# Local attention: queries stay unnormalised until the exponential, and inverse norms come from a power on GpSimd

**Trace summary.** One profiled execution on the slowest core, in us unless ns is written; L12 is line 12 of the kernel. 1 busy time (PEld: TensorE's weight loads), 2 busy tenths in 40 slices (PEclk: granted clock), 3 DMA queues, 4 the chain that ended last, 5 costly groups with the idle time before them and its releaser, 6 DMA issues.

```text
span 695.6 us, 9216 instructions
## 1 busy us (share of the span) xinstructions
PE 554.7 (80%) x3586; PEld 357.9 (51%) x3586; DVE 407.8 (59%) x925; ACT 258.3 (37%) x552; POOL 145.8 (21%) x155
## 2 busy tenths in 40 slices
PE   5997957267697999996895675999767675999858
PEld 3635545237354466664543232777634242677734
DVE  5768967776576554455755699234332699223333
ACT  2352443232253322221354253355533254335531
POOL 4702132212101000001203478000012477000010
PEclk9997555687899799998898597589989597559989
DMA  9200000000000000003200004000000004000000
GB/s 325 103 1 1 0 1 0 1 0 1 0 1 1 1 0 1 0 1 146 78 1 0 0 1 101 8 1 2 2 0 0 0 1 94 15 1 2 2 0 30
DMA packets 6030, 16.12 MB, mean 23 GB/s; under 512 B 2012, under 2 KB 3122, under 8 KB 5219
## 3 DMA queue, kind: packets, MB, share of 16 engines
q1 hardware_dynamic: 5986, 15.53, 7.0%
HBM read 11.28 MB, written 0.52 MB: 17 GB/s over the span
## 4 chain that ended last, share of the span: by engine, by line
PE 60%; DVE 28%; ACT 6%; issue 3%; POOL 1%; DMA 1%; POOLq 0%; SPq 0%; DVEq 0%; ACTq 0%
PE bank L1516 6%; DVE rotBbuf L1709 5%; PE bank L1315 4%; PE bank L1306 4%; PE bank L1317 4%; PE bank L577 4%; PE bank L1779 3%; PE bank L1466 3%; PE bank L1545 3%; PE bank L1532 3%; PE bank L529 2%; PE bank L1562 2%; PE bank L537 2%; PE bank L587 2%; DVE ss L1684 2%
## 5 line engine op out<-in xcount | busy, mean ns | idle before, releaser
L386 POOL TENSOR_TENSOR rstd<-veps,neg_half 128x4 f32<-128x4 f32 x20 | 20.8, 1040 | 372.5 <-DVE veps L351 372.5
L1466 PE MATMUL bank<-late_buf,yT 128*128 128x512 f32 x96 | 58.8, 757 | 16.6 <-ACT yT L1588 9.5
L1439 POOL TENSOR_TENSOR rotAbuf<-qnbuf,wdT_buf 128x512 f32<-128x512 f32 x32 | 53.0, 1677 | 29.7 <-DVE qnbuf L1696 17.7
L1516 PE MATMUL bank<-kbuf,qbuf 64*64 64x128 f32 x512 | 47.2, 340 | 0.0
L1489 PE MATMUL bank<-w_keys,rotAbuf 128*128 128x128 f32 x128 | 23.1, 335 | 29.1 <-DVE rotAbuf L1718 29.0
L1388 DVE SCALAR_TENSOR_TENSOR big<-bank,w_mb,big 128x512 f32<-128x512 f32 x32 | 24.0, 751 | 36.4 <-ACT big L1336 36.4
L1516 PEld LDWEIGHTS bank<-kbuf,qbuf 64*64 64x64 f32 x512 | 37.3, 171 | 13.6 <-issue 13.6
L1336 ACT ACTIVATE big<-bank,w_mb 128x512 f32<-128x512 f32 x32 | 22.0, 687 | 59.6 <-PE bank L1317 59.6
L1466 PEld LDWEIGHTS bank<-late_buf,yT 128*128 128x128 f32 x96 | 21.0, 236 | 41.0 <-issue 19.3
L1737 DVE RECIPROCAL rec<-bank 128x4 f32<-128x4 f32 x32 | 5.8, 182 | 60.9 <-PE bank L1562 60.9
L1489 PEld LDWEIGHTS bank<-w_keys,rotAbuf 128*128 128x128 f32 x128 | 17.9, 171 | 44.4 <-DVE rotAbuf L1718 43.0
(11 more groups left out here) (289 smaller groups left out, 1202.1 us busy)
## 6 DMA issues: line engine op xcount, KB each, us to landing
late_buf<-in_mL SPq DMA_DIRECT2D x3, 1024.0 KB
big<-big SPq DMA_DIRECT2D x4, 520.0 KB, 5.7
big<-big SPq DMA_DIRECT2D x4, 390.0 KB, 3.7
late_buf<-in_lLqkv SPq DMA_DIRECT2D x1, 1536.0 KB, 6.3
w_keys<-in_keys SPq DMA_DIRECT2D x1, 979.5 KB
w_query<-in_query SPq DMA_DIRECT2D x1, 768.0 KB, 6.3
late_buf<-in_lLw SPq DMA_DIRECT2D x1, 682.0 KB, 8.6
X<-in_x SPq DMA_DIRECT2D x2, 256.0 KB, 5.0
```

Of the source, the lines that this page charges most:

```text
L1439: gp.tensor_tensor(rotA[b][:, a, :, :], qn[b][:, a, :, :], tabC[:, t, a:a + 1, :].to_broadcast([P, LH, LD]), ALU.mult)\
L1466: ins = te.matmul(bank[b][j][:, :], yT[b][:, t * P:(t + 1) * P], W["lLqkv"][:, l, j * LHD:(j + 1) * LHD], start=True, stop=True)
L1516: ins = te.matmul(bank[b][f][w * WIN:(w + 1) * WIN, c * P:(c + 1) * P], qrT[b][r, c, at:at + WIN], krT[b][r, c, at:at + P], start=False, s ...
```

**Timings so far.**

| what | value |
|---|---|
| time, median of 3 runs | 696.33 us (693.7 to 698.76) |
| profiled execution, its own time | 697.46 us |
| its span in the profile | 695.6 us |
| granted TensorE clock, mean | 0.838 |
| busy: PE, DVE, ACT, POOL | 554.7, 407.8, 258.3, 145.8 us |
| window 386 to 436 us (preparation, layer 0) | PE 31.87, DVE 45.51, ACT 19.97, POOL 36.96 us busy, clock 0.77 |
| window 436 to 495 us (attention, layer 0) | PE 57.38, DVE 20.17, ACT 31.19, POOL 0.19 us busy, clock 0.82 |
| window 556 to 602 us (around the preparation, layer 1) | PE 33.65, DVE 36.41, ACT 21.22, POOL 29.35 us busy, clock 0.76 |

**Computes.**

```python
q, k, v = jnp.split(shift_token(x) @ wqkv, 3, axis=-1)      # to heads
q = q / jnp.clip(jnp.linalg.norm(q, axis=-1, keepdims=True), 1e-12) * qs
k = k / jnp.clip(jnp.linalg.norm(k, axis=-1, keepdims=True), 1e-12) * ksc
q, k = q * cos * scale + rotate_half(q) * sin * scale, k * cos / scale + rotate_half(k) * sin / scale
# each window of 64 queries (times 8) sees its own keys and those of the window before
sim = jnp.einsum('bhwid,bhwjd->bhwij', bq, bk)              # masked
out = jnp.einsum('bhwij,bhwjd->bhwid', jax.nn.softmax(sim, axis=-1), bv)
x = x + out @ wo
```

**Modification.** The normalised copy of k is made as before, by VectorE out of PSUM. The copy of q is made without its norm, by ScalarE. The inverse norm of q is kept for each tile, and goes into the scale of the exponential; the bias of it, the negated maximum, is multiplied by it (`nmx`). The inverse norms of both are computed by GpSimd, as a maximum and a power of -0.5, for unit u+2 between the two products of the rotation of unit u and the sum of k's rotation of unit u; those of units 0 and 1 come first. ScalarE's square root and VectorE's maximum and reciprocal are gone. The sine product of q's rotation reads q from PSUM, in four operations a unit for q and k together in place of two.

```diff
@@ -213,8 +213,8 @@
 
         krT = [t[:, :].rearrange("p (a s) -> p a s", a=NPAIR) for t in kbuf]
         ss = two("ss", [P, 2, LH])
-        ssc = two("ssc", [P, 2, LH])
-        rs = two("rs", [P, 2, LH])
+        nmx = two("nmx", [P, LH])
+        rs = two("rs", [P, NT, 2, LH])
         rotA = [t[:, :].rearrange("p (a h d) -> p a h d", a=2, h=LH) for t in rotAbuf]
         rotB = [t[:, :].rearrange("p (a h d) -> p a h d", a=2, h=LH) for t in rotBbuf]
         qn = [t[:, :].rearrange("p (a h d) -> p a h d", a=2, h=LH) for t in qnbuf]
@@ -1429,18 +1429,33 @@
                                        W["lqsr"][:, l, a:a + 1, :].to_broadcast([P, NT, LD]), ALU.mult)
             ins.then_inc(tab_ready, 1)
             pool.wait_ge(tab_ready, l + 1)
+
+            def inverse_norms(u):
+                t, b = divmod(u, B)
+                pool.wait_ge(ss_ready[b], NT * l + t + 1)
+                gp.tensor_scalar(ss[b][:, :, :], ss[b][:, :, :], 1e-24, None, ALU.max).then_inc(norm_sb[b], 1)
+                pool.wait_ge(norm_sb[b], 2 * (NT * l + t) + 1)
+                gp.tensor_tensor(rs[b][:, t, :, :], ss[b][:, :, :],
+                                 neg_half[:, :].rearrange("p (a h) -> p a h", a=2), ALU.pow).then_inc(norm_sb[b], 1)
+
+            for u in range(B):
+                inverse_norms(u)
             for u in range(B * NT):
                 t, b = divmod(u, B)
                 n = NT * l + t
-                pool.wait_ge(qn_ready[b], n + 1)
+                pool.wait_ge(sq_sb[b], n + 1)
                 if n:
                     pool.wait_ge(qkT_psum[b], n)
                 for a in range(2):
+                    if a:
+                        pool.wait_ge(qn_ready[b], n + 1)
                     gp.tensor_tensor(rotA[b][:, a, :, :], qn[b][:, a, :, :],
                                      tabC[:, t, a:a + 1, :].to_broadcast([P, LH, LD]), ALU.mult)\
                         .then_inc(rot_ready[b], 1)
+                if u + 2 < B * NT:
+                    inverse_norms(u + 2)
                 pool.wait_ge(rot_ready[b], 2 * n + 2)
-                pool.wait_ge(rotB_ready[b], n + 1)
+                pool.wait_ge(rotB_ready[b], 2 * n + 2)
                 gp.tensor_tensor(rotA[b][:, 1, :, :], rotA[b][:, 1, :, :], rotB[b][:, 1, :, :], ALU.add)\
                     .then_inc(kr_ready[b], 1)
 
@@ -1474,6 +1489,7 @@
                 project(u, (0, 1))
                 project(u, (2,))
             pe.wait_ge(qn_ready[0], NT * l + 1)
+            pe.wait_ge(sq_sb[0], NT * l + 1)
             project(2, (0, 1))
             for u in range(B * NT):
                 t, b = divmod(u, B)
@@ -1492,6 +1508,7 @@
                 if u + 3 < B * NT:
                     t1, b1 = divmod(u + 1, B)
                     pe.wait_ge(qn_ready[b1], NT * l + t1 + 1)
+                    pe.wait_ge(sq_sb[b1], NT * l + t1 + 1)
                     project(u + 3, (0, 1))
                 if u + 2 < B * NT:
                     pe.wait_ge(qkT_sb[b], n + 1)
@@ -1594,8 +1611,11 @@
                 if t:
                     act.wait_ge(ss_ready[b], n)
                 for a in range(2):
-                    ins = sc.activation(prT[b][:, a * LHD:(a + 1) * LHD], bank[b][a][:, :], ACT.Square)
-                ins.then_inc(sq_sb[b], 1)
+                    sc.activation(prT[b][:, a * LHD:(a + 1) * LHD], bank[b][a][:, :], ACT.Square)
+                if t:
+                    act.wait_ge(rot_ready[b], 2 * n - 1)
+                sc.activation(qn[b][:, 0, :, :], bank[b][0][:, :].rearrange("p (h d) -> p h d", d=LD), ACT.Copy)\
+                    .then_inc(sq_sb[b], 1)
 
             def values(u):
                 t, b = divmod(u, B)
@@ -1609,15 +1629,9 @@
                 sc.activation(Vn[b][:, t, :, 0:LD], bank[b][2][:, :].rearrange("p (h d) -> p h d", d=LD),
                               ACT.Copy).then_inc(v_sb[b], 1)
 
-            def norms(u):
-                t, b = divmod(u, B)
-                act.wait_ge(ss_ready[b], NT * l + t + 1)
-                sc.activation(ssc[b][:, :, :], ss[b][:, :, :], ACT.Sqrt).then_inc(norm_sb[b], 1)
-
             for u in range(2):
                 turned(u)
                 squares(u)
-                norms(u)
                 values(u)
             squares(2)
             for u in range(B * NT):
@@ -1629,8 +1643,6 @@
                 sc.activation(krT[b][:, :, WIN + t * P:WIN + (t + 1) * P],
                               bank[b][2][:, :].rearrange("p (c q) -> p c q", c=NPAIR), ACT.Copy)\
                     .then_inc(qkT_sb[b], 1)
-                if u + 2 < B * NT:
-                    norms(u + 2)
                 if u + 3 < B * NT:
                     squares(u + 3)
                 if u + 2 < B * NT:
@@ -1640,9 +1652,9 @@
                 t, f, b = UNITS[u]
                 act.wait_ge(sub_sb[b], 2 * (NT * l + t) + f + 1)
                 for c in range(FH):
-                    at = f * FH + c
+                    at, h = f * FH + c, 2 * c + f
                     ins = sc.activation(Pn[b][f][:, c * P:(c + 1) * P], bank[b][f][:, c * P:(c + 1) * P], ACT.Exp,
-                                        bias=mx[b][:, at:at + 1])
+                                        bias=nmx[b][:, at:at + 1], scale=rs[b][:, t, 0, h:h + 1])
                 ins.then_inc(p_sb[b], 1)
 
             def turned_copy(u):
@@ -1680,41 +1692,52 @@
                 n = NT * l + t
                 dve.wait_ge(sq_sb[b], n + 1)
                 if t:
-                    dve.wait_ge(norm_sb[b], n)
+                    dve.wait_ge(norm_sb[b], 2 * n)
                 v.tensor_reduce(ss[b][:, :, :], prT[b][:, 0:2 * LHD].rearrange("p (a h d) -> p a h d", a=2, h=LH),
                                 AX.X, ALU.add).then_inc(ss_ready[b], 1)
+
+            def rotate(u, a):
+                t, b = divmod(u, B)
+                n = NT * l + t
+
+                if a:
+                    dve.wait_ge(qn_ready[b], n + 1)
+                    if t:
+                        dve.wait_ge(kr_ready[b], n)
+                else:
+                    dve.wait_ge(qkv_psum[b], n + 1)
+                    if t:
+                        dve.wait_ge(qr_ready[b], n)
+                src = qn[b][:, 1, :, :] if a else bank[b][0][:, :].rearrange("p (h d) -> p h d", d=LD)
+                for h in range(2):
+                    ins = v.tensor_tensor(rotB[b][:, a, :, h * H2:(h + 1) * H2], src[:, :, (1 - h) * H2:(2 - h) * H2],
+                                          tabS[:, t, a, h * H2:(h + 1) * H2].rearrange("p (u d) -> p u d", u=1)
+                                          .to_broadcast([P, LH, H2]), ALU.mult)
+                ins.then_inc(rotB_ready[b], 1)
 
             def normalise(u):
                 t, b = divmod(u, B)
                 n = NT * l + t
-                dve.wait_ge(norm_sb[b], n + 1)
-                link(dve, v.tensor_scalar(rs[b][:, :, :], ssc[b][:, :, :], 1e-12, None, ALU.max))
-                link(dve, v.reciprocal(rs[b][:, :, :], rs[b][:, :, :]))
+                dve.wait_ge(norm_sb[b], 2 * n + 2)
                 if t:
                     dve.wait_ge(rot_ready[b], 2 * n)
-                for a in range(2):
-                    ins = v.tensor_tensor(qn[b][:, a, :, :], bank[b][a][:, :].rearrange("p (h d) -> p h d", d=LD),
-                                          spread(rs[b][:, a, :], LD), ALU.mult)
-                ins.then_inc(qn_ready[b], 1)
-
+                v.tensor_tensor(qn[b][:, 1, :, :], bank[b][1][:, :].rearrange("p (h d) -> p h d", d=LD),
+                                spread(rs[b][:, t, 1, :], LD), ALU.mult).then_inc(qn_ready[b], 1)
+
+            dve.wait_ge(tab_ready, l + 1)
             square_sums(0)
+            rotate(0, 0)
             square_sums(1)
             normalise(0)
-            dve.wait_ge(tab_ready, l + 1)
             for u in range(B * NT):
                 t, b = divmod(u, B)
                 n = NT * l + t
-                dve.wait_ge(qn_ready[b], n + 1)
-                for h in range(2):
-                    ins = v.tensor_tensor(rotB[b][:, :, :, h * H2:(h + 1) * H2],
-                                          qn[b][:, :, :, (1 - h) * H2:(2 - h) * H2],
-                                          tabS[:, t, :, h * H2:(h + 1) * H2].rearrange("p a (u d) -> p a u d", u=1)
-                                          .to_broadcast([P, 2, LH, H2]), ALU.mult)
-                ins.then_inc(rotB_ready[b], 1)
+                rotate(u, 1)
                 if u + 1 < B * NT:
+                    rotate(u + 1, 0)
                     normalise(u + 1)
                 dve.wait_ge(rot_ready[b], 2 * n + 1)
-                dve.wait_ge(rotB_ready[b], n + 1)
+                dve.wait_ge(rotB_ready[b], 2 * n + 1)
                 v.tensor_tensor(rotA[b][:, 0, :, :], rotA[b][:, 0, :, :], rotB[b][:, 0, :, :], ALU.add)\
                     .then_inc(qr_ready[b], 1)
                 if u + 2 < B * NT:
@@ -1727,8 +1750,11 @@
                 dve.wait_ge(s_psum[b], XS + m + 1)
                 if t:
```

(7 more changed lines are left out.)

**Forecast.** The prediction took a loop of waits across engines in each layer's preparation as the bound: at 10 us a turn, 21 to 24 us a layer, about 42 us for two, so 738 us, with 715 to 757 us 8 times in 10.

**Effect.** New time over old: 1.0921, so slower.

The changed kernel takes 761.11 us (759.59 to 761.44) where the kernel before takes 697.09 us: a ratio of 1.0921, 95% interval 1.0876 to 1.0966. The direction was forecast rightly, but the time is over the end of the range, 757 us. Of the kernels timed further down, one has a run in a slower state, the fourth of the one that takes 678.71 us (697.26 us at a mean granted clock of 0.836, the others at 0.864 to 0.866), and its ratio goes by the other three.

A forecast was written before the change was run, and what follows sets the result against it.

The forecast's parts named there:

- VectorE sets the pace: Layer preparation: VectorE's sums of squares start 5.69 us apart; were it still the pace, some 15 us won.
- the power's place closes the loop: Preparation: power ahead of k's sum on GpSimd makes a turn 8.1 to 10.5 us in place of 5.69.
- The power of 16 columns: GpSimd's inverse norms in preparation: estimated 3 us, or about 1.1 if most of it is fixed.
- The first k sum: Start of each layer's preparation, the first turn before the loop closes: adds about 3 to 5 us.
- The last two units: End of each layer's preparation, paced by GpSimd's products and sum: give back about 3 us.
- The turn itself: Preparation, one k sum to the next: 7.0 us plus the power, 8.1 to 10.5, about five a layer.
- a little: Preparation: the low clock that waiting TensorE may get in some turns adds a little; no size given.
- The sum: Whole kernel: 21 to 24 us a layer at 10 us a turn, two layers about 42 us, 738 us.
- the scaled maximum hides behind TensorE: Attention proper: the scaled maximum on VectorE is hidden by TensorE; no size given.
- The rival: GpSimd in preparation, tested by moving the power behind k's sum: kernel stays at or over 750 us; no chance given.

The follow-up runs named there:

- the queries' part alone: Against the kernel before: queries unnormalised and scaled exponential as in the changed kernel, but ScalarE's root and VectorE's maximum and reciprocal put back; 678.71 us, ratio 0.9758.

**Why the direction was right and the size too small.**

The cause of the slowdown is a loop of waits that the change closes in the preparation of each local attention layer. GpSimd computes the inverse norms of unit u+3 ahead of k's sum of unit u+1. Those inverse norms need the projection of u+3, which TensorE issues only after the transposes of k of unit u, which need k's sum of unit u. So the sums of k follow each other 11.5 to 12.1 us apart where the kernel before did a unit in 5.69, though in the 94 us of layer 0's preparation no engine is busy for more than 60. With GpSimd's order alone changed, the inverse norms behind k's sum, the kernel took 27.5 us more than the kernel before in place of 64.0, and the two preparations were 42.8 us shorter; this shows the order to be the main cause. With the power (2.93 us) replaced in its place by a product of 0.22 us, which leaves the inverse norms out, the kernel was still 28.8 us slower than before, in its one run: without any power the loop still turns in 8.1 to 9.4 us.

Point by point:

- That VectorE sets the pace before, 5.69 us a unit, and that relieving it could win some 15 us over 16 units: right in kind. With the queries' part alone, the root and the reciprocal left where they were, VectorE's step fell to 4.98 us and the preparations to 57.2 and 54.2 from 62.3 and 60.7 us, 11.6 us less. The kernel took 2.4% less than before, but most of what goes beyond the 11.6 us lies in attention stages at a higher granted clock (1.00 for 0.84 in layer 0). The power on GpSimd, and its place in the order, turned this gain into the loss.
- That the power's place closes the loop, and which links it has: right, link by link in the timeline.
- The power of 16 columns: forecast 3 us, measured 2.93. The working behind it, a quarter-microsecond of start and the rest of the 1.04 us for 4 columns growing with the columns, gives 3.4; that the rounder 3 fitted is luck. From the two sizes I estimate 0.16 us a column and 0.41 at the start.
- The first k sum, forecast 3 to 5 us later: 23.5 us after the first projection in place of 19.7, 3.8 later, in layer 1 3.2. The last two units, forecast to give back 3 us: 10.4 in place of 14.1 us, 3.6 back, in layer 1 3.5.
- The turn itself: this is the step that failed. The forecast took k's transposes at 0.55 and the two projected blocks at 1.83 us from rows where TensorE ran at the high clock, and gave the low clock that a waiting TensorE may get only "a little". In the turns TensorE waits 4.7 to 6.3 us for k's sum, and then runs these links, in the turn that starts at 414.48 us, in 1.12 and 3.45 us at a granted clock of 0.50, which is 1.2 GHz. That is 2.2 us more than the forecast's terms. In some turns the clock rises during the projection and the excess is smaller: the ten turns took 119.3 us, where the forecast, at 10 us a turn, had 100. Those 19 us are most of the miss of 23.
- The sum: the forecast gave 21 to 24 us a layer and then 42 us for two, the low end of its own terms, so 738 us. With the measured turns, 738 and 19 make 757. The other 4 us are as many as those by which layer 0's projections began later, 378.85 in place of 374.81. They are no part of the loop: TensorE's busy time up to there was 303.88 in place of 299.93 us for the same instructions, and in the five other kernels that work began at 376.2 to 381.6 us. Why is not shown.
- That this is the clock, and that it comes from the waiting, was tested by giving TensorE 40 more transposes a step to do while it waits. The turn fell to 9.98 us, the granted clock of the five turns in layer 0 rose from 0.70 to 1.00, and the kernel came out 52.0 us over the kernel before in place of 64.0, although it did more work. A low clock that belongs to the stage or to the chip's heat would not have gone with the wait. Nine of ten turns went so; one, at 11.67 us, had the low clock for part of its projection after a wait of 1.95 us, for which nothing here gives the reason. With 20 more, which left waits of about 4 us, the kernel was 65.1 us over the kernel before: no gain. The wait and the clock may hold each other up, as a slower projection makes the turn and with it the wait longer; this is argued from the links, not tested by itself. The Trainium skill, in "TensorE: Matmul & The Clock Gate", Part 1, says that a hardware monitor halves TensorE's clock after it has been idle and restores it when it is busy again; the trace agrees, 12.13 us a turn with the wait left idle, 9.98 with it filled.
- That the scaled maximum hides behind TensorE in the attention proper: right. TensorE is idle for 2.9 and 2.8 us of the two attention stages before, for 2.8 and 2.9 after. Their times changed by +4.7 and -5.9 us, with the granted clock (0.84 to 0.78 in layer 0, 0.78 to 0.87 in layer 1), which nearly cancels.

The rival, that 2.93 us of power in series on GpSimd is the cost wherever it stands, holds for a part only. With the order mended the step is 7.58 us, of which GpSimd is busy for 7.36, so the load still costs 1.9 us a unit against the kernel before.

**What to carry to other kernels.**

Before a step is put into an in-order queue, ask what its input waits for, and whether that waits, through the other engines' fixed orders, for something behind it in the same queue: here the change cost 9%, and moving one operation behind one sum gave back over half of that, some 36 us. When such a loop is summed, take TensorE's links at the clock it will have after the new wait, not at the one it has in the busy stage before. A change of two parts should be timed in parts: with the queries' part alone the preparations are 11.6 us shorter than before, and the kernel took 2.4% less, in part at a higher clock in the attention stages.

**What the runs showed of the hardware.**

- A power on GpSimd takes 1.04 us for 128x4 and 2.93 us for 128x16, where a product of 128x16 takes 0.22.
- VectorE's sum of q's rotation (both inputs in SBUF, 128x512) takes 0.68 us in the kernel before. In the changed kernel it starts as GpSimd begins its second product, and takes 1.73 to 1.75 us, in all 16 cases; it ends 0.55 us after that product does (at 418.74 and 418.19 us, in one turn). Not every overlap does this: in the kernel before the sum starts at 407.47 us, GpSimd's product at 407.63, and the sum still takes 0.68; with the queries' part alone it starts 1.0 us into GpSimd's two products and takes 0.81. GpSimd's product fell from 1.68 to 1.29 us on the mean; in the changed kernel the two engines' sine and cosine products no longer run side by side, which may be the reason but was not tested. The Trainium skill, in "GPSIMD Engine Reference", in the table of its section 1, "Specifications", says that GpSimd's SBUF interfaces are shared with VectorE and contended by VectorE's instructions with two SBUF inputs; the trace agrees in the 1.74 us of the changed kernel.
- An exponential of 128x128 whose scale and bias are both read for each partition from a tile takes 0.46 us, with only its bias read so 0.37; in the attention proper ScalarE's busy time rose from 33.6 to 38.1 us in layer 0, while TensorE's idle time there stayed at 2.9 and 2.8 us.
